# Waiting input rotations of the opening: their sums on GpSimd instead of VectorE

**Profile.** One profiled execution on the slowest core, in us unless ns is written; L12 is line 12 of the kernel. 1 busy time (PEld: TensorE's weight loads), 2 busy tenths in 40 slices (PEclk: granted clock), 3 DMA queues, 4 the chain that ended last, 5 costly groups with the idle time before them and its releaser, 6 DMA issues.

```text
span 533.9 us, 7086 instructions
## 1 busy us (share of the span) xinstructions
PE 511.8 (96%) x2322; PEld 414.1 (78%) x2322; DVE 422.2 (79%) x679; ACT 404.4 (76%) x661; POOL 393.8 (74%) x265
## 2 busy tenths in 40 slices
PE   9999998989999999999999999999999999899995
PEld 6587776768878888778887888877887887677784
DVE  8999989994795877985879477998479487897585
ACT  3756496488878798778878888797887878788872
POOL 7999367668958586896866688596886856599973
PEclk9999999989999999999999999999999999999999
DMA  8426859663439558354555846476443657531233
GB/s 287 185 80 191 180 122 244 209 154 127 152 81 274 159 161 226 120 156 126 189 166 155 248 122 187 120 206 188 158 158 82 155 157 237 157 119 40 80 119 119
DMA packets 24437, 85.41 MB, mean 160 GB/s; under 512 B 2896, under 2 KB 3920, under 8 KB 20304
## 3 DMA queue, kind: packets, MB, share of 16 engines
q1 hardware_dynamic: 19792, 68.17, 36.8%
q0 software_dynamic: 4608, 16.78, 17.2%
HBM read 68.16 MB, written 16.78 MB: 159 GB/s over the span
## 4 chain that ended last, share of the span: by engine, by line
PE 64%; DVE 10%; POOL 10%; ACT 8%; issue 5%; DMA 2%; ACTq 0%; POOLq 0%; SPq 0%; DVEq 0%
PE pu L415 12%; PE py L441 8%; PE py L443 7%; PE py L449 7%; PE pu L421 6%; PE pf L487 6%; PE pf L482 6%; PE pf L469 3%; POOL s_lo L920 3%; PE pu L405 3%; POOL rstd L913 3%; DVE pu L1108 2%; POOL st_lo L906 2%; DMA x_b<-x_dram 2%; ACT g L674 2%
## 5 line engine op out<-in xcount | busy, mean ns | idle before, releaser
L441 PE MATMUL py<-st_hi,ct_hi 128*128 128x512 f32 x256 | 103.9, 406 | 8.4 <-ACT py L649 8.2
L935 POOL TENSOR_TENSOR g<-g 128x1024 f32<-128x1024 f32 x32 | 77.6, 2427 | 36.8 <-ACT g L674 36.8
L443 PE MATMUL py<-st_hi,ct_lo 128*128 128x512 f32 x256 | 100.8, 394 | 0.0
L1078 DVE TENSOR_TENSOR prod<-pu,tab 128x1024 f32<-128x1024 f32 x30 | 36.7, 1224 | 72.1 <-PE pu L421 71.0
L920 POOL TENSOR_TENSOR s_lo<-g,s_hi 128x1024 fp32r<-128x1024 f32 x32 | 78.6, 2458 | 17.2 <-ACT s_hi L695 17.2
L906 POOL TENSOR_TENSOR st_lo<-st,st_hi 128x1024 fp32r<-128x1024 f32 x32 | 76.9, 2404 | 18.8 <-ACT st_hi L620 18.8
L649 ACT ACTIVATE py<-x_b,d_sb 128x512 f32<-128x512 f32 x124 | 80.8, 683 | 8.1 <-DMA x_b<-x_dram 2.5
L674 ACT ACTIVATE g<-py 128x1024 f32<-128x1024 f32 x64 | 65.2, 1019 | 22.2 <-PE py L449 22.2
L449 PE MATMUL py<-st_lo,ct_hi 128*128 128x512 f32 x256 | 68.6, 390 | 0.4 <-POOL st_lo L906 0.4
L896 POOL TENSOR_TENSOR x_lo<-x_a,x_hi 128x1024 fp32r<-128x1024 f32 x24 | 58.6, 2445 | 9.9 <-ACT x_hi L614 9.9
L441 PEld LDWEIGHTS py<-st_hi,ct_hi 128*128 128x128 f32 x256 | 48.6, 190 | 22.3 <-issue 12.0
(11 more groups left out here) (164 smaller groups left out, 1059.7 us busy)
## 6 DMA issues: line engine op xcount, KB each, us to landing
x_b<-x_dram SPq DMA_DIRECT2D x29, 1024.0 KB, 5.7
g<-x_dram POOLq DMA_DIRECT2D x32, 512.0 KB, 7.5
out_dram<-res SPq DMA_DIRECT2D x64, 256.0 KB, 2.0
x_a<-x_dram SPq DMA_DIRECT2D x28, 512.0 KB, 4.5
x_b<-x_dram SPq DMA_DIRECT2D x4, 512.0 KB, 7.1
g<-ct_dram SPq DMA_DIRECT2D x1, 1024.0 KB, 8.3
g<-wt_dram SPq DMA_DIRECT2D x1, 1024.0 KB, 11.0
x_a<-x_dram SPq DMA_DIRECT2D x1, 1024.0 KB, 8.5
```

What stands on the lines that cost most here:

```text
L441: nc.tensor.matmul(py[:, k, :], ct_hi[:, 2 * d + c, P * h:P * h + P], st_hi[:, c, :], start=False, stop=False, skip_group_check=True)
L443: nc.tensor.matmul(py[:, k, :], ct_lo[:, 2 * d + c, P * h:P * h + P], st_hi[:, c, :], start=False, stop=False, skip_group_check=True)
L935: nc.gpsimd.tensor_tensor(total, total, g2[:, e, :, :], ALU.add).then_inc(added, 1)
```

**Old kernel.**

| quantity | value |
|---|---|
| time, median of 3 runs | 536.51 us (535.97 to 536.67) |
| time of the profiled execution | 535.72 us |
| its span | 533.9 us |
| busy over the span: TensorE, VectorE, ScalarE, GpSimd | 96%, 79%, 76%, 74% |
| TensorE busy in 20-30, 30-40, 40-50, 50-60 us | 9.93, 10.00, 10.00, 9.66 us |
| VectorE busy in the same stretches | 9.66, 9.83, 9.77, 9.74 us |
| GpSimd busy in the same stretches | 10.00, 10.00, 9.37, 3.72 us |
| TensorE's waits listed from 48 to 130 us | all for ScalarE's seeds of py (L649), 5.8 us in 7 waits |

**Reference program.**

```python
B, L, H, P = 4, 2048, 512, 128
def s5(x, ...):                                   # once forward, once on the flipped sequence
    Lambda_bar = exp(Lam * Delta)                 # complex, one per state
    Bu = x @ B_bar.T                              # complex, (B, L, P)
    xs = associative_scan(x_t = Lambda_bar * x_{t-1} + Bu_t)
    ys = real(xs @ C_tilde.T) + D * x
    return gelu(ys)
x = layernorm(x + s5_fwd(x) + flip(s5_bwd(flip(x))))
w = clip(round(weight / scale), -1, 1) * scale    # scale = mean |weight|
x = layernorm(x + x @ w.T)
```

**Change tried.** For the waiting halves of the opening, VectorE writes its two products to two other buffers instead of to prod and back into PSUM, and GpSimd makes the two sums from there into v. The buffers are r for q = 1 and 5, slot 3 of g for q = 2, and res for q = 9, all of which the layer uses later; new waits on v_ready order the uses. In GpSimd's program the sums stand at the end of step q of the opening.

```diff
+POOLED = [q for q in range(LEAD) if not live(q)]          # 1, 2, 5, 9
+        v_ready = sem("v_ready")
+        def pooled(q):
+            k = POOLED.index(q)
+            if k == 1:
+                return g[:, 3, 0:2, :], g[:, 3, 2:4, :]
+            if q == POOLED[-1]:
+                return res[:, 0:2, :], res[:, 2:4, :]
+            return tuple(r[:, e, :, :].rearrange("p h w -> p (h w)").rearrange("p (c t) -> p c t", c=2)
+                         for e in range(2))
...
 # ScalarE, gelu
+                    elif e == 0 and G_SLOT[key] == 3:
+                        act.wait_ge(v_ready, 4)
 # ScalarE, scaled, pair 0
+                    act.wait_ge(v_ready, 2 * len(POOLED) - 2)
...
 # GpSimd
+            def waiting_sums(q):
+                pool.wait_ge(in_products, q + 1)
+                pool.wait_ge(rotated, q + 1)
+                first, second = pooled(q)
+                slot = V_SLOT[HALVES[q].visit]
+                nc.gpsimd.tensor_tensor(v[:, slot, 0, :], first[:, 0, :], second[:, 1, :], ALU.add).then_inc(v_ready, 1)
+                nc.gpsimd.tensor_tensor(v[:, slot, 1, :], first[:, 1, :], second[:, 0, :], ALU.subtract)\
+                  .then_inc(v_ready, 1)
...
                 if q == 2:
                     out_weights_low(B_)
                     constants_setup()
+                if q in POOLED:
+                    waiting_sums(q)
...
 # VectorE
+            def products_for_pool(q):
+                d = HALVES[q].visit[2]
+                u = banks(in_banks(q))
+                if q == 1:
+                    dve.wait_ge(sincos_ready, 2)
+                if q == POOLED[-1]:
+                    dve.wait_ge(ct_turned, 1)
+                if POOLED.index(q) >= 2:
+                    dve.wait_ge(v_ready, 2 * (POOLED.index(q) - 1))
+                dve.wait_ge(u_done, q + 1)
+                first, second = pooled(q)
+                V.tensor_tensor(first, u, wide(d, 0), ALU.mult).then_inc(in_products, 1)
+                V.tensor_tensor(second, u, wide(d, 1), ALU.mult).then_inc(rotated, 1)
             def rotate_in(q):
+                if q in POOLED:
+                    products_for_pool(q)
+                    return
...
 # VectorE, scan
+                made = [i for i, o in enumerate(POOLED) if HALVES[o].visit == s]
+                if made:
+                    dve.wait_ge(v_ready, 2 * made[0] + 2)
```

**Forecast.** The prediction took TensorE as the limit of the opening, later waiting on ScalarE's seeds that follow TensorE's own output. 536.5 us plus 3.2 us standstill plus 0.8 us clock gave 540.5 us, range 538.3 to 542.5.

**Outcome.** The kernel now needs 0.81% more time.

| quantity | before | after |
|---|---|---|
| time, median (after: 5 runs) | 536.51 us | 540.91 us (539.49 to 541.18) |
| ratio, 95% interval | | 1.0081 (1.0061 to 1.0102) |
| span of the profiled execution | 533.9 us | 539.2 us |
| time of the profiled execution | 535.72 us | 541.02 us |
| busy VectorE, GpSimd | 422.2, 393.8 us | 413.0, 403.1 us |

What follows compares the result with a forecast made beforehand.

Steps and rivals of the forecast that it cites:

- clock term: After TensorE's standstill at the low product: a possible clock fall costing 1.6 us, half of it counted, 0.8 us.
- VectorE's relief is worth about 0: Opening: sums taken from VectorE, two of 0.69 us in each of four rotations, buy idle time, about 0.
- GpSimd takes 1.2 us a sum, and the low part ends near 56.7 us: GpSimd's queue, q = 1 and 2: 4.8 us of sums ahead of the low part, which before ended at 52.04 us.
- TensorE stands still for about 3.2 us: At the product needing the low part of the second states: TensorE waits for GpSimd, about 3.2 us.
- 4.7 - 1.4: Low part's delay of 4.7 us less the 1.4 us margin before the product at 53.41 us: about 3.2 us.
- The clock costs 0.8 us, half of 1.6 us, as it may not fall: Behind the standstill: eight products at 3.48 against 1.90 us would cost 1.6 us; half taken, 0.8 us.
- The price of a fall, 1.6 us: Eight products took 3.48 us after a 2.15 us wait, 1.90 us at full clock: 1.6 us more.
- Later sums cost a few tenths at most: Sums of q = 5 and 9 fall where GpSimd has gaps: a few tenths at most.
- The later waits follow TensorE and swallow nothing: Waits at 112 us and further on follow TensorE, so the delay travels to the end; otherwise 536.5 us.
- The sum, 540.5 us: Whole kernel: 536.5 + 3.2 + 0.8 = 540.5 us; chance of slower by over 0.2% 0.86.

**Why the prediction held, and what is open in its clock term.**

The main cause of the 4.4 us is shown: in GpSimd's in-order queue the sums of the first two waiting halves stand ahead of the low part of the second states, which TensorE needs. The low part ended at 56.45 us instead of 52.04 us, TensorE waited 2.48 us for it and started the product that needs it 3.1 us later than before (56.50 against 53.41 us), and in the profiled execution its clock fell for the matmuls behind the wait. Four added sums of the same size at those places, without the rest of the change, slowed the kernel as much (540.41 against 536.08 us); the change with these sums moved behind the low part took 535.80 us.

Point by point:

- *VectorE's relief is worth about 0.* Held. VectorE looked full (9.7 to 9.8 of 10 us busy in each stretch from 20 to 60 us), yet after the change it idled 1.80 us for TensorE ahead of 32.66 us. TensorE had work of its own, 9.9 to 10 of each 10 us from 20 to 50 us. With all sums on GpSimd but out of the way the kernel was 0.3 us faster by medians, with an interval from none to 1.8 us.
- *GpSimd takes 1.2 us a sum, and the low part ends near 56.7 us.* Held: 1.25 us and 56.45 us. The same sum takes 0.60 us from start to start on VectorE before the change (28.92 to 29.52 us), so it is 2.1 times as long on GpSimd. The Trainium skill, "GPSIMD Engine Reference", section "3.1 Elementwise — side-by-side cycle accounting", gives a ratio of 1.96 for an fp32 addition of two tensors at N = 2048. By that ratio, the trace with 2.1 agrees nearly.
- *TensorE stands still for about 3.2 us.* Place and size held. The 3.2 us (4.7 - 1.4 is 3.3) are the shift of the low product's start, and it shifted by 3.1 us, both with the change (53.41 to 56.50 us) and with the added sums alone (to 56.51 us). TensorE's idle time is shorter, 2.48 and 2.75 us, as it came there 0.4 and 0.2 us later in these executions.
- *The clock costs 0.8 us, half of 1.6 us, as it may not fall.* The price of a fall, 1.6 us, held: the stretch from the low product through the input products behind it took 5.35 instead of 3.63 us, 1.7 us more. As an average the half stays open, and for the profiled execution it was too small: the fall came in full, and the one that the kernel before already had behind its wait at 112 us came as well. With the added sums alone the clock fell here too, but stayed up at the wait near 117 us, and that gave 1.6 us back. So a fall behind the new wait isn't always one more fall. The Trainium skill, "TensorE: Matmul & The Clock Gate", section "Part 1: The HAM clock gate", names two rates for this engine, a half and a full one. The trace agrees with that, with 0.43 us for a 512-column matmul behind the wait and 0.23 us elsewhere.
- *Later sums cost a few tenths at most.* Held: those of q = 5 and 9 kept their places in the kernel that took 535.80 us.
- *The later waits follow TensorE and swallow nothing.* Held for this delay. TensorE's matmuls ran 4.8 us behind those of the kernel before at 61 us and 5.3 us behind at the end; the wait of 2.15 us at 112 us was 2.16 us long after the change. Of the 5.3 us, 3.1 came with the late low part, 1.7 from the clock and 0.5 near 90 us, where ScalarE waited 1.98 instead of 1.48 us for a transfer of x. That the change causes the last isn't shown: the kernel with the moved sums also lost 0.8 us near 90 us. There the wait for a transfer at 101 us swallowed 0.6 us of it, so these waits can swallow a delay, though they did not swallow this one.
- *The sum, 540.5 us against 540.91 us.* Partly luck. The forecast added 4.0 us; the medians rose by 4.4 us, but the two profiled executions lie 5.3 us apart, as that of the kernel before was 0.8 us below its median. Half of a fall and nothing for 90 us were forecast; a whole one and 0.5 us near 90 us stand in the profile.

What stays open: how often the clock falls behind this wait in runs that weren't profiled, and so how the 4.4 us of the medians divide between wait and clock. The granted clock averages 0.992 over the change's five runs and 0.996 over 31 of the kernel before, so some of the loss is probably clock; the one run of the added sums at 0.998 was 2.6 us slower than the kernel before at such a clock, so the larger part seems to be the wait.

**What to carry to other kernels.**

Work given to a second engine is paid at its place in that engine's queue: look for what stands behind it, who needs that, and with how much margin. Here the low part was ready 1.4 us before TensorE needed it, and the sums made it 4.4 us later (56.45 instead of 52.04 us), while a few instructions later the same queue had 2.98 and 4.40 us of idle time for the same work, as GpSimd's timeline before the change shows:

```profile
55.84 0.86 POOL L930 DMA_DIRECT2D g<-x_dram  x1 [2.98 <-ACT g L674]
61.10 2.38 POOL L906 TENSOR_TENSOR st_lo<-st,st_hi 128x1024 fp32r<-128x1024 f32 x1 [4.40 <-ACT st_hi L620]
```

And a busy engine is worth relieving only where the engine that sets the end waits for it: VectorE lost 9 us of work here, and with the sums out of the way the kernel was 0.3 us faster at the medians.

**What the runs showed that was not expected.**

By medians the loss isn't in proportion to the delay. With two, three and four sums ahead of the low part, the others moved behind it, TensorE waited 0.80, 1.58 and 2.48 us, but the kernels were 1.1, 1.1 and 4.4 us slower than before; of the three profiles only the last had half clock right behind this wait. Runs with nearly all of the clock granted (0.998 or 0.999) look different. There the kernel before took 535.1 us (median of nine runs), and it was 0.6 us more with two sums ahead (one run), 1.7 us with three (median of five) and 2.6 us with the four added sums alone (one run). These steps go with the waits of 0.80, 1.58 and 2.75 us. As far as so few runs show, the loss is the wait plus what the clock adds in some executions.

The length of a wait alone doesn't decide whether the clock falls. Before, it fell behind the wait of 2.15 us that ends at 112.31 us, and eight products took 3.48 us. In the kernel with the added sums the wait before the same products is 2.15 us as well (117.59 us), and they took 1.93 us (117.59 to 119.52 us), at full clock. With two sums ahead it was the same: a wait of 2.15 us, then 1.93 us (115.93 to 117.86 us).
